# A fused Mamba and mixture-of-experts kernel: the prologue's norm, modulation and first rows put in another order

## The edit

In VectorE's order, chunk 1's statistics, root and apply move ahead of the first convolution. The second part of the modulation weights gets a semaphore of its own and is loaded ahead of the other weights, as is chunk 1's input. TensorE makes the modulation in three pieces: ahead of chunk 0's transposes (with 4 instead of 8 idle matmuls before), behind them, and behind the input projections; the eight x projection products then follow one another. TensorE makes the first B row from `bc_low` with a matmul of one row of ones, and its load and copy are dropped. GpSimd begins the diagonals once chunk 1's norm is applied, and makes its half of dt * u ahead of gating w_out. In the later stages ScalarE takes the z tanh of a slot ahead of the router's part.

```diff
-        NLOAD = 16 * (KH + 7)
+        NLOAD = 16 * 7
@@ sync engine
-            for dst, src in [(w_xp, x_proj), (w_dt, dt_proj), (b_dt, dt_b), (a_neg, a_log), (d_sk, d_skip)]:
-                sp.dma_start(dst[:], src).then_inc(weights_in, 16)
             for k in range(KH):
-                sp.dma_start(wmod_sb(k)[:, 2 * H:], wmod[:, k, 2 * H:]).then_inc(weights_in, 16)
-            for dst, src in [(w_out, out_proj), (w_rt, router)]:
-                sp.dma_start(dst[:], src).then_inc(weights_in, 16)
+                sp.dma_start(wmod_sb(k)[:, 2 * H:], wmod[:, k, 2 * H:]).then_inc(mod_in, 16)
             def load_x(c):
-                if c >= 2:
-                    sp.wait_ge(x_arrived, c * 16)
+                sp.wait_ge(x_arrived, c * 16)
...
             load_x(1)
+            for dst, src in [(w_xp, x_proj), (w_dt, dt_proj), (b_dt, dt_b), (a_neg, a_log), (d_sk, d_skip),
+                             (w_out, out_proj), (w_rt, router)]:
+                sp.dma_start(dst[:], src).then_inc(weights_in, 16)
             write_bc(0)
...
                     sp.wait_ge(bc_written, 16)
-                    load_b(0, 0, 0)
@@ GpSimd
             pool.wait_ge(dve_setup, 1)
+            pool.wait_ge(xn_ready, 2)
             for b in range(DB):
...
+            make_dtu(0)
             pool.wait_ge(setup_done, 1)
             pool.wait_ge(weights_in, NLOAD)
             nc.gpsimd.tensor_tensor(w_out[:], w_out[:], ga_row[:].to_broadcast([P, DB, H]), ALU.mult) \
                 .then_inc(w_out_gated, 1)
-            make_dtu(0)
@@ ScalarE
-                sca.wait_ge(b_arrived[hf], (g + 1) * 16)
+                sca.wait_ge(b_arrived[hf], b_loads(g, hf) * 16)
...
-                    if c % 2 == 0 and b_in_psum(p, i):
+                    if c % 2 == 0 and b_in_psum(p, i) and (p > 0 or i > 0 or c > 0):
                         copy_b(p, i, c // 2)
                     decay(p, i, c, 0)
...
+                    if scan:
+                        gate_piece(p, k)
                     if moe:
                         router(m, k)
-                    if scan:
-                        gate_piece(p, k)
@@ VectorE, first chunk
                 setup_attention()
+                dve.wait_ge(xn_ready, 1)
+                dve.wait_ge(x_arrived, 2 * 16)
+                norm_stats(pre_step, pre_sync, x_tok[1], TT)
+                norm_root(pre_step, pre_sync, TT, 2 * TT)
+                dve.wait_ge(piece_ready, KH)
+                norm_apply(x_norm_in, x_tok[1], TT, xn_ready)
                 conv(0)
...
                 silu(DB - 1)
-                dve.wait_ge(xn_ready, 1)
-                dve.wait_ge(x_arrived, 2 * 16)
-                norm_stats(pre_step, pre_sync, x_tok[1], TT)
                 setup_rest()
-                norm_root(pre_step, pre_sync, TT, 2 * TT)
                 dve.wait_ge(dt_ready, 2)
                 v.tensor_tensor(dtu[:, 0:2, :], dt[0][:, 0:2, :], u[:, 0:2, :], ALU.mult).then_inc(dtu_first, 1)
-                dve.wait_ge(piece_ready, KH)
-                norm_apply(x_norm_in, x_tok[1], TT, xn_ready)
@@ TensorE
-                modulation(SA, GA).then_inc(mod_ready, 1)
-                keep_busy(bank[7], 8)
+                modulation(SA, GA, gate_ps[0]).then_inc(mod_ready, 1)
+                keep_busy(bank[7], 4)
+                pe.wait_ge(mod_in, 16 * KH)
+                modulation(CB, CB + 1, late_mod)
...
                     last.then_inc(piece_ready, 1)
+                modulation(SB, SB + 1, late_mod)
                 pe.wait_ge(piece_read, KH)
...
                     last.then_inc(piece_ready, 1)
+                modulation_rows()
                 pe.wait_ge(weights_in, NLOAD)
...
-                    elif b < DB - 2:
-                        modulation(SB + b, SB + b + 1)
-                    else:
-                        modulation_rows()
                 pe.wait_ge(piece_read, KH + 1)
                 for b in range(DB):
                     mm(piece_bank(KH + DB + 1 + b)[:], w_dt[:, b * P:(b + 1) * P], dt_low[:], start=True, stop=True) \
                         .then_inc(piece_ready, 1)
+                    if b == 1:
+                        pe.wait_ge(piece_read, KH + 2)
+                        pe.wait_ge(dve_setup_steps, 4)
+                        mm(b_bank(0)[:], ones[0:1, :], bc_low[0:1, :], start=True, stop=True).then_inc(b_ps_ready, 1)
```

More of the change, by code:

```diff
@@ L167, in b_copies, with b_loads @@
             return (before + i) * HALVES + hf + 1
+        def b_loads(g, hf):
+            return g + hf
         def in_seam(p, i, c, e):
@@ L215, in adaln_mamba_moe @@
         conv_in = sem("conv_in")
+        mod_in = sem("mod_in")
         weights_in = sem("weights_in")
@@ L887, in setup_rest @@
                 dve.wait_ge(mod_ready, 2)
-                step(v.tensor_copy(mod_col[:, SB * KH:], gate_ps[0][:, SB * KH:6 * KH]))
+                step(v.tensor_copy(mod_col[:, SB * KH:], gate_ps[1][:, H + SB * KH:H + 6 * KH]))
                 step(v.tensor_copy(ga_row[:, 0, :], gate_ps[1][:, 0:H]))
@@ L951, in inputs @@
                 elif r == 0:
-                    dve.wait_ge(b_arrived[hf], (g + 1) * 16)
+                    dve.wait_ge(b_arrived[hf], b_loads(g, hf) * 16)
                 b_row = b_bank(p)[:].rearrange("p (a t) -> p a t", a=1) if in_psum else b_rep[:, hf:hf + 1, :]
@@ L1237, in keep_busy, with modulation @@
                     mm(ps[:], zeros_bf[:, 0:P], zeros_bf[:], start=True, stop=True)
-            def modulation(first, end):
+            def modulation(first, end, dst):
                 for j in range(first * KH, end * KH):
                     for k in range(KH):
-                        last = mm(gate_ps[0][:, j:j + 1], wmod_sb(k)[:, j * P:(j + 1) * P], c_rep[:, k, 0:1],
+                        last = mm(dst[:, j:j + 1], wmod_sb(k)[:, j * P:(j + 1) * P], c_rep[:, k, 0:1],
                                   start=(k == 0), stop=(k == KH - 1))
                 return last
+            late_mod = gate_ps[1][:, H:]
             def modulation_rows():
-                modulation(GB, 6)
+                modulation(GB, 6, late_mod)
                 for k in range(KH):
```

## What the kernel has to compute

```python
mod = (silu(c) @ wmod).reshape(1, 6, 1, 256)
sa, ca, ga, sb, cb, gb = (mod[:, i] for i in range(6))      # |ga|, |gb| at least 0.25, sign kept
h = layernorm(x) * (1 + ca) + sa                            # x: 1 x 2048 x 256, fp32
x = x + ga * mamba(h)
h = layernorm(x) * (1 + cb) + sb
x = x + gb * moe(h)                                         # 64 experts, top 8, and a shared one

def mamba(h):
    u, gate = split(h @ in_proj.T, 2)                       # 512 channels each
    u = silu(causal_conv(u, 4 taps) + conv_b)
    dt_r, B, C = split(u @ x_proj.T, [128, 144])            # B and C: 16 states
    dt = softplus(dt_r @ dt_proj.T + dt_b)
    state = exp(dt * A) * state + (dt * u) * B              # along the sequence, 16 states a channel
    y = sum over states(state * C) + u * D
    return (y * silu(gate)) @ out_proj.T
```

## Baseline

| | |
|---|---|
| median of 3 runs | 1021.53 us (1021.37 to 1021.55) |
| profiled execution | 1022.52 us, span 1020.7 us |
| TensorE busy | 947.5 us (93%) |
| VectorE busy | 832.2 us (82%) |
| GpSimd busy | 614.1 us (60%) |
| ScalarE busy | 383.8 us (38%) |
| granted TensorE clock from 47 to 62 us | 0.77 |
| granted TensorE clock from 82 to 122 us | 0.96 |

### Profiler output for the unedited kernel

The page is one execution under the profiler, slowest core; times in us unless marked ns, Lnnn a source line. Parts: engine busy times, 40 slices in busy tenths (PEclk is TensorE's granted clock), DMA queues, the critical chain, the costliest instruction groups (busy, mean ns, idle before and its releaser), DMA issues.

```text
span 1020.7 us, 9566 instructions
## 1 busy us (share of the span) xinstructions
PE 947.5 (93%) x2416; PEld 428.4 (42%) x2416; DVE 832.2 (82%) x1167; ACT 383.8 (38%) x618; POOL 614.1 (60%) x542
## 2 busy tenths in 40 slices
PE   7788976889989999889999999899999999999997
PEld 3333422434434445434344446344444554444443
DVE  5998998999998897999999879999999663334443
ACT  3446555244444443444444343444444111111111
POOL 3288676679787894679878784699999600000000
PEclk9989999989999999999999999999999999999999
DMA  5121112245444453354445552445555323444441
GB/s 192 55 82 62 63 65 73 99 134 160 143 138 141 139 165 115 98 166 154 132 132 155 149 174 82 145 160 182 164 183 167 114 77 119 128 129 128 130 128 52
DMA packets 84507, 129.57 MB, mean 127 GB/s; under 512 B 11740, under 2 KB 32860, under 8 KB 84324
## 3 DMA queue, kind: packets, MB, share of 16 engines
q1 hardware_dynamic: 84144, 128.41, 39.7%
q10 hardware_dynamic: 308, 0.54, 0.2%
HBM read 126.01 MB, written 2.90 MB: 126 GB/s over the span
## 4 chain that ended last, share of the span: by engine, by line
PE 66%; DVE 23%; issue 6%; ACT 2%; POOL 1%; DMA 0%; DVEq 0%; SPq 0%; ACTq 0%; POOLq 0%
PE bank L1351 18%; PE bank L1362 18%; PE bank L1340 18%; DVE states L971 8%; DVE d_bu L956 5%; PE bank L1379 3%; PE bank L1311 2%; PE bank L1271 1%; PE bank L1402 1%; DVE bank L929 1%; DVE bank L988 1%; PE bank L1301 1%; POOL prod L493 1%; DVE act L979 1%; PE bank L1237 1%
## 5 line engine op out<-in xcount | busy, mean ns | idle before, releaser
L493 POOL TENSOR_TENSOR prod<-states,c_repl 128x512 f32<-128x512 f32 x256 | 329.6, 1293 | 138.4 <-DVE states L971 120.5
L971 DVE TENSOR_TENSOR_SCAN states<-bank,carry,d_bu 128x512 f32<-128x512 f32 x248 | 314.1, 1278 | 3.6 <-DVE d_bu L956 2.6
L629 ACT ACTIVATE bank<-dt,a_neg 128x512 f32<-128x512 f32 x256 | 176.0, 690 | 253.0 <-DVE states L971 252.8
L502 POOL TENSOR_TENSOR y<-y,prod 128x512 f32<-128x512 f32 x192 | 246.4, 1284 | 21.8 <-issue 0.3
L1340 PE MATMUL bank<-h_moe,w_gu 128*128 128x512 f32 x512 | 244.8, 600 | 10.9 <-DVE inter L998 10.8
L1351 PE MATMUL bank<-h_moe,w_gu 128*128 128x512 f32 x512 | 243.9, 599 | 10.5 <-DVE bank L988 10.5
L1362 PE MATMUL bank<-inter,w_down 128*128 128x512 f32 (+1 forms) x528 | 248.3, 593 | 1.4 <-DVE inter L998 1.4
L645 ACT ACTIVATE act<-bank 128x512 f32<-128x512 f32 x132 | 78.6, 595 | 260.8 <-PE bank L1340 235.7
L1351 PEld LDWEIGHTS bank<-h_moe,w_gu 128*128 128x128 f32 x512 | 97.4, 191 | 135.3 <-issue 120.1
L1340 PEld LDWEIGHTS bank<-h_moe,w_gu 128*128 128x128 f32 x512 | 94.6, 191 | 140.0 <-issue 139.4
L1362 PEld LDWEIGHTS bank<-inter,w_down 128*128 128x128 f32 (+1 forms) x528 | 99.7, 190 | 123.7 <-issue 123.2
(11 more groups left out here) (143 smaller groups left out, 530.1 us busy)
## 6 DMA issues: line engine op xcount, KB each, us to landing
w_gu<-pair_w SPq DMA_DIRECT2D x132, 256.0 KB, 2.7
w_rep<-w_scratch SPq DMA_DIRECT2D x264, 128.0 KB, 3.1
w_down<-pair_w SPq DMA_DIRECT2D x132, 128.0 KB, 2.6
b_rep<-bc_scratch SPq DMA_DIRECT2D x64, 256.0 KB, 3.7
c_repl<-bc_scratch SPq DMA_DIRECT2D x64, 256.0 KB, 3.7
x_tok<-x_in SPq DMA_DIRECT2D x4, 512.0 KB, 4.5
out_dram<-x_mid SPq DMA_DIRECT2D x4, 512.0 KB, 2.8
w_in<-in_proj SPq DMA_DIRECT2D x1, 1024.0 KB, 6.7
```

Source lines behind the costliest of these rows:

```text
L493: nc.gpsimd.tensor_tensor(prod[:, r, e, :], states[:, hf, d, :], c_repl[:, hf, :], ALU.mult).then_inc(prod_done[hf], 1)
L502: nc.gpsimd.tensor_tensor(y[:, d, :], y[:, d, :], prod[:, r, e, :], ALU.add).then_inc(acc_done, 1)
L629: nc.scalar.activation(da_bank(p, i, c, e)[:], dt[p % 2][:, d, :], ACT.Exp, scale=a_neg[:, d, bass.ds(i * HALVES + c // 2, 1)]).then_inc(d ...
L971: v.tensor_tensor_scan(states[:, hf, d, :], da_bank(p, i, c, e)[:], d_input[:, e, :], carry[:, d, bass.ds(i * HALVES + hf, 1)], ALU.mult, ...
```

## On the chip

The edit hardly moved the run time (-0.26%).

The changed kernel takes 1019.25 us (median of 14 runs, 1015.62 to 1020.56) against 1021.50 us before (14 runs, 1020.02 to 1023.38): a ratio of 0.9974, 95% interval 0.9967 to 0.9981. Timed again beside 11 runs of the kernel before it took 1018.11 us, ratio 0.9959 (0.9944 to 0.9974). It is faster, by 2 to 4 us and not by the 6.7 us that were forecast.

What follows compares the result with a forecast made beforehand. The prediction took a serial chain through all engines to bound the kernel until the first scan, then mostly VectorE and TensorE. The scan 7.3 us sooner, 6 to 7 us lasting, perhaps 1 us from TensorE's clock: 1014.8 us, range 1011.8 to 1018.3.

Steps and rivals of the forecast that it cites:

- Chunk 1's norm fits into VectorE's 5.40 us pause, and the first convolution starts 0.3 us later: Before the first convolution: about 4.3 us statistics and root plus 1.38 us apply fill VectorE's idle time; 0.3 us later.
- Late weights or rows: Prologue: late loads hold the first convolution some 4 us, GpSimd then stalls first scans another 4; 1023.8 us, slower 0.03.
- The terms add up to a last softplus near 38.4 us and a scan 7.3 us sooner: Before the first scan: last softplus 40.4 to 38.4 us (2.9 gained, 0.9 and 0.3 lost), decay near 40.4 us.
- The low-rank rows come 2.9 us sooner without modulations between the x projections: TensorE before the first scan: removing modulations brings low-rank rows, four softplus and B row about 2.9 us sooner.
- TensorE's row holds the third dt product back by 0.9 us: TensorE before the first scan: making the first B row there delays the third dt product by 0.9 us.
- VectorE loses 2.38 and 2.21 us to steps beside GpSimd, and ScalarE 2.22 us to the row through DRAM: Before the first scan: two tiny norm steps, 0.17 us elsewhere, run long beside GpSimd; ScalarE waits 2.22 us for B.
- GpSimd's two operations stand ahead of its first product, so 6 to 7 of 7.3 us last: GpSimd near the first scan: two 2.36 us operations put its first product at 43.2 instead of 49.2 us.
- TensorE's clock may stay up behind the first scan and give 1 us: Ahead of the state sums: TensorE's pause shrinks from 5.7 to about 2 us; clock 0.77 may rise, giving 1 us.
- At the seams between the stages the sooner z tanh gives nothing: At the seams: no gain, since in the first one VectorE scans until 207.09 us and only then takes the gate.

## Looking back

### Why the prediction was right in direction and wrong in size

The forecast was 1014.8 us, within 1011.8 to 1018.3; measured were 1019.25 us, and 1018.11 us when timed again. Faster was right, but the forecast gain was three times the measured one, and 1.6 times when timed again (4.2 us).

**The main cause.** The first scan starts only 1.12 us sooner (46.63 against 47.75 us), because the first convolution starts 4.64 us later (23.70 against 19.06 us). A second trace of the same kernel has 46.02 and 23.09 us. The change puts a modulation, with a wait for its weights, ahead of chunk 0's transposes, and another behind them. The weights came at 13.45 us, when the transposes' own input was ready as well, so the wait cost next to nothing; the modulation took until 15.18 us at the half clock. With four idle matmuls instead of eight before it, TensorE's granted clock stayed at 0.50, the 1.2 GHz level, until about 22 us, through transposes and first projections; before the change it was back at 1.00 by 14 us. Of the 4.64 us, 1.79 had arisen by the start of the transposes, 0.47 more by the start of ScalarE's step behind them, 0.61 more by the start of the projections, where the second modulation stood, and 1.77 more from there to the convolution, where the first projection reached ScalarE after 3.79 us instead of 2.02. With these modulations moved behind the input projections and eight idle matmuls, and all else of the change kept, the first convolution started at 20.10 us, the first scan at 43.17 us, and the kernel took 1016.84 us against 1022.34 us before (ratio 0.9950, 0.9932 to 0.9968), inside the forecast range. The changed kernel timed again had 0.9959 (0.9944 to 0.9974), so the gain is plain at the first scan and not clear of the noise in the kernel's time. With eight idle matmuls alone the scan came at 47.55 us, with the move alone at 45.38 us, so both parts of the cause count, and only their removal together gave the 3.46 us back.

Point by point:

- *Chunk 1's norm fits into VectorE's 5.40 us pause, and the first convolution starts 0.3 us later.* This is the step that failed. The norm alone would have held the convolution back by 1.4 us in the changed kernel's trace (it ended at 20.45 us, its rows having landed at 14.8 us), and by 0.3 and 0.65 us in two traces with the modulations moved (19.35 and 19.71 us). But the sum looked at VectorE alone and gave no time to the modulations put into TensorE's path to the same convolution, nor to the four idle matmuls taken out ahead of them: it put at 0.3 us what measured 4.64. Late weights or rows were named as the risk, priced at some 4 us at the convolution in a slower kernel. The size came true by luck: the weights were in time, chunk 1's rows landed 1.1 us later than assumed and did not hold it, and the modulations' own work and the slow clock made it up. GpSimd's stall of another 4 us, the second half of that case, did not come: its half of dt * u began at 44.41 us, 0.07 us behind the last softplus.
- *The terms add up to a last softplus near 38.4 us and a scan 7.3 us sooner.* They add up to 38.7 us (40.4 less 2.9, plus 0.9 and 0.3) and a scan 7.0 us sooner. Of the 6.2 us that are missing at the first scan, 4.3 lie at the convolution, 0.9 at the low-rank rows, 0.35 at the third dt product, 0.3 in this sum and 0.3 between the last softplus and the scan (2.29 us, where the sum had 2.0). Nor do the terms given for the slower case make 1023.8 us: twice 4 us on the forecast is 1022.8.
- *The low-rank rows come 2.9 us sooner without modulations between the x projections.* Measured 1.99 us from the last u to the copy of B and C. The term was read from when block 3's input was ready, 30.67 us, to when its products began, 34.09 us; but block 2's products ran until 32.30 us. So 1.8 us behind them could be won, and some 0.3 us ahead of them, as they began at 30.22 us though their input was ready near 29.9 us.
- *TensorE's row holds the third dt product back by 0.9 us.* ScalarE's second and third softplus start 2.11 us apart where 0.86 us is the normal step, so 1.25 us: the product of one row took 1.12 us, nearly that of a full one.
- *VectorE loses 2.38 and 2.21 us to steps beside GpSimd, and ScalarE 2.22 us to the row through DRAM.* The mechanism held. From the copy of B and C to the first scan the stretch fell from 11.04 to 7.27 us. With the row through DRAM put back it is 8.71 us, so the row gives 1.44 us and the rest of the change the other 2.33 us, by one trace of each. With chunk 1's norm put back it stayed 7.27 us in a run whose copy was late, and ScalarE still ended last. How the 2.33 us divide between the norm's place and GpSimd's order was not settled. The Trainium skill, SBUF — State Buffer, "Who interferes with whom", says that VectorE and GpSimd share a pair of ports and that a VectorE instruction with two inputs in SBUF contends with a GpSimd one that reads SBUF. The trace agrees: the square of rstd took 2.21 us beside GpSimd's 2.34 us and 0.16 us in the changed kernel, where GpSimd stands still. The step of 2.38 us reads a single tensor, so two inputs are not its reason; it too stood beside a GpSimd operation (2.36 us) and took 0.17 us where GpSimd stood still.
- *GpSimd's two operations stand ahead of its first product, so 6 to 7 of 7.3 us last.* The order was right and cost 0.94 us here: the first product starts at 49.02 instead of 49.20 us though the scan is 1.12 us sooner.
- *TensorE's clock may stay up behind the first scan and give 1 us.* It did, and gave 1.6 us: TensorE pauses 1.66 us there instead of 5.74, its clock was 1.00 from 47 to 62 us instead of 0.77, and the lead grew from 0.17 us at GpSimd's first carry copy to 1.78 us at the second. The time between these copies was 7.11 us at 0.77, 6.44 us in the one kernel at 0.89 (the row through DRAM), and 5.49 to 5.50 us in the six traces at 1.00. By the fifth copy the lead was 3.25 us, and these other 1.5 us stood in no term. From 62 to 90 us the kernel before was granted 0.88 and took 25.39 us from the second copy to the fifth; the changed kernel had 1.00 and took 23.92. That may be luck and not the change: with the modulations moved and eight idle matmuls it was 0.88 and 25.39 us again. The two together made most of the measured gain.
- *At the seams between the stages the sooner z tanh gives nothing.* Between the 16th and 18th carry copies, across the first seam, both kernels take the same time: 38.83 us before, 38.82 us after.

### What to carry to other kernels

Filling one engine's pause is safe only if what else moved does not stand on another engine's way to the same point: trace each input of the operation behind the pause, here TensorE's transposes and projections as well as VectorE's norm. Work put ahead of the critical work has to be priced at the clock of that stretch (here 1.73 us where it takes 0.98 us at the full clock), and a wait for a load at its landing time, which here was harmless. Idle matmuls that hold TensorE's clock are part of the critical path: shorten them or put other work behind them only with the durations of the matmuls after them in view, and put tiny matmuls where they hide.

### What was not expected of the hardware

- Eight idle matmuls of 3.57 to 3.58 us brought the clock back for the projections in all three traces of changed kernels in which transposes followed them at once (16 projection matmuls in 7.13 us), and not in the one in which modulations of one column stood between (9.04 us). In both traces with four idle matmuls and modulations behind them, and in the one with four and transposes, the projections ran slow too (8.82 to 9.35 us).
- A fall of the clock can sit elsewhere in each execution of the same code. The modulations (most of them pairs of one column, 0.36 us each), moved into one run behind the projections, were followed by a fall in two of four traces (x projections in 9.24 and 9.08 us) and by none in the other two (8.09 us each). The Trainium skill, TensorE: Matmul & The Clock Gate, Part 1, says that the gate's timing does not start with the kernel, so that the same kernel has a varying number of slow matmuls. These traces agree as far as the place of a fall goes. The ten times of the kernel with four idle matmuls and moved modulations lie in two groups, four within 1014.32 to 1015.13 us and five within 1020.19 to 1020.84 us; that the clock parts them is a guess, as neither group has a trace.
- So leads wander, by 1.5 us within the first stage (from 62 to 90 us) and by more after it. The changed kernel's lead went from 3.37 us at the 16th carry copy to 6.45 us at the 35th, and back to 3.36 us at the 51st. Across the last seam of these, from the 49th to the 51st copy, it took 32.44 us with a granted clock of 0.89, the kernel before 30.77 us with 0.94. A gain of some microseconds in the prologue is read at the first scan and from marks soon behind it, and its time only from many runs.
